# Attention of 16 narrow heads: scores and maxima from one float32r stack in the 64-row shape

## Chip, cores, metric

One core of a Trainium2 chip. The metric is the device time of one execution of the whole program in microseconds, lower is better.

## The reference, cut to what matters

```python
x = x + attn(layernorm(x), Wq, Wk, Wv, Wo)     # x: (4, 1024, 128), 16 heads of 8
x = x + ffn(layernorm(x), wr, br, w1, b1, w2, b2)   # 8 experts, the best one per token

def attn(x):
    q, k, v = (x @ Wq.T), (x @ Wk.T), (x @ Wv.T)       # as (B, S, 16, 8)
    q, k = rope(q), rope(k)
    scores = einsum('bhqd,bhkd->bhqk', q, k) / sqrt(8)
    ctx = einsum('bhqk,bhkd->bhqd', softmax(scores), v)
    return ctx @ Wo.T
```

All is float32. The routing takes an argmax over eight scores, so q and k enter the scores with their full precision.

## The kernel before, in words

The program runs four blocks behind each other, with a barrier of all engines between them: `project_inputs`, `attend`, `route`, `expert_ffn`. The change lies in the first two.

**Projection** (`project_inputs`, L187 to L392), one batch of 1024 rows at a time, b = 0 to 3. VectorE norms the rows (L154 to L184, L308), PE transposes them into `tp_ps` (L374), ScalarE copies them to `xn_t` (L347), PE multiplies by the weights of q and k (L381, f32) and of v (L387). VectorE turns q and k by the rope table into `qk_rot` (L316). A value is then cut into three bf16 pieces whose sum is the value: piece 0 by a cast on VectorE (L320), the rest by a subtraction on POOL (L283), piece 1 by a cast on ScalarE (L358), piece 2 by a second subtraction on POOL (L287). ScalarE copies v from PSUM to `v_stage` (L355) ahead of its two casts, and the casts stand ahead of the next batch's `xn_t`. SP stores the pieces to `q_parts` and `k_parts` in DRAM (L255) and v with a column of ones to `v_ones` (L259). Piece 0 of the next batch waits until the store of this one has landed (`parts_out`, L319), the copies of v until `v_ones` has (L352). After batch 1 is issued, SP loads the first stack of maxima (L268), then goes on with batches 2 and 3. POOL fills rows of ones in the score stacks ahead of batch 0 (L294).

**Attention** (`attend`, L395 to L662), 16 iterations i, each of one batch and four heads j. There are two kinds of product of q and k:

- *maxima*: a query tile of 128 rows times all 1024 keys, in two halves `kh` of 512 columns, into `m_ps` (L604). VectorE takes the greatest value of a row over both halves (L542); the negated maxima, transposed (L548), are the shift of the softmax. Of the nine products of pieces seven are used: 56 rows. `max_q` and `max_k` hold them twice, in rows 0 to 55 and 64 to 119, and the halves `kh` = 0 and 1 are computed in the two row groups. Two buffers of `m_ps`, two banks each.
- *scores*: a key tile of 128 rows times 512 queries, transposed scores into `s_ps` (L623), 72 rows of products and three rows that add the shift in three bf16 pieces: 75 rows, from the stacks `exp_q`, `exp_k`. Three banks of `s_ps`. ScalarE takes the exponential into `probs` (L578), and PE multiplies by v and the column of ones (L634), nine columns of weights for each of four heads, which go to four column groups of one bank `o_ps`.

An iteration has 16 steps t. In step t PE does, in this order (L638 to L651): the four V products of step t, two score tiles, two pairs of maxima halves for the *next* iteration, two score tiles. The score tiles run seven ahead of V (`LEAD`): tile 4t+7+k. Tile n waits until the exponential of tile n-3 has freed its bank (L620). V of step t waits for the four exponentials of the step (L628), and at t = 0 and 8 for the copy of `o_ps` by ScalarE (L568, L631). A pair of maxima waits until the reduction two before it has freed the buffer (L601). Matmuls start in the order in which they are written. Ahead of iteration 0 all 32 pairs of its maxima are computed with nothing beside them (L654), and behind them the first seven score tiles.

POOL cuts the shift into three pieces (L517 to L524), SP stores them to `shift_rows` and loads them into the rows of the stack (`store_shift`, L448 to L456). In iteration i SP issues, in this order (L469 to L487): the second half of the shift of i, 12 loads of the maxima stack of i+2, 6 loads of the score stack and one of v for i+1, the store of the context's first half, the first half of the shift of i+1, the store of the second half. Stacks and v have two buffers each.

## Time and profile before

| | us |
|---|---|
| median of three runs (1031.14, 1033.82, 1033.47) | 1033.47 |
| the profiled execution | 1033.67 |
| its span, first to last instruction | 1030.7 |
| PE busy, share of the span | 87% |
| VectorE (DVE) | 77% |
| ScalarE (ACT) | 62% |
| GpSimd (POOL) | 15% |
| mean granted TensorE clock, share of 2.4 GHz | 0.912 |

PE's matmuls are pipelined and their ends are modelled, so its share says how long it had something in flight, not how well it was used. The shares are averages over four blocks with different limits; the rows below are taken by stage. PEld is TensorE's weight load, which can overlap a matmul; SPq is SyncE's queue, where an issue of a DMA stands with its own time. A row of a timeline merges instructions of the same line that follow each other without a gap (x8), and in brackets stands the engine's idle time ahead of them and what ended it.

### The profile page before, as it was taken

The numbers are of one execution on the slowest core, as the hardware profiler recorded it, in microseconds if no ns is written. First come the engines' busy times: TensorE is split into PE (matmuls) and PEld (weight loads), VectorE is DVE, ScalarE is ACT, GpSimd is POOL, SyncE is SP. The second block draws the span as 40 slices with busy tenths as digits, with TensorE's granted clock in tenths as the row PEclk, the third lists the DMA queues.
The fourth block names the chain that finished last, engine by engine and source line by source line (L and its number), as shares of the span: only waits on it lengthen the run. The fifth ranks groups of instructions, "written<-read, shape, count | busy, mean of one in ns | idle before, by whom it ended". The sixth has DMA issues, their size and how long they took to land. (4 is left out here: it accounts for less than half of the span.)

```text
span 1030.7 us, 20019 instructions
## 1 busy us (share of the span) xinstructions
PE 898.4 (87%) x5185; PEld 297.0 (29%) x5186; DVE 795.6 (77%) x1174; ACT 635.9 (62%) x1212; POOL 153.5 (15%) x274
## 2 busy tenths in 40 slices
PE   4735899999999999999999999999987487369996
PEld 2410122222222222222222222222214476236664
DVE  6929799999999999999999999999901466636664
ACT  1220488888888888888888888888884011023331
POOL 4650000000000000000000000000000143314444
PEclk9765699999999999999999999999997666579999
DMA  4555132241332522414224133252334842322221
GB/s 112 181 168 177 46 97 78 81 124 56 103 96 62 134 60 87 116 54 122 76 80 126 52 104 94 63 134 55 92 119 132 290 135 89 81 51 74 67 68 33
DMA packets 62173, 102.24 MB, mean 99 GB/s; under 512 B 19915, under 2 KB 40782, under 8 KB 55905
## 3 DMA queue, kind: packets, MB, share of 16 engines
q1 hardware_dynamic: 58752, 95.06, 32.4%
q0 software_dynamic: 2816, 6.32, 1.8%
q10 hardware_dynamic: 576, 0.53, 0.2%
q8 instruction: 13, 0.21, 0.1%
q14 instruction: 16, 0.12, 0.0%
HBM read 76.55 MB, written 25.84 MB: 99 GB/s over the span
## 5 line engine op out<-in xcount | busy, mean ns | idle before, releaser
L542 DVE TENSOR_REDUCE neg_max<-m_ps 128x1 f32<-128x1024 f32 x512 | 601.6, 1219 | 59.9 <-PE m_ps L604 58.8
L578 ACT ACTIVATE probs<-s_ps 128x512 f32<-128x512 f32 x1024 | 553.9, 597 | 137.6 <-PE s_ps L623 132.9
L623 PE MATMUL s_ps<-exp_q,exp_k 75*128 75x512 bf16 x1024 | 311.7, 386 | 3.6 <-ACT probs L578 3.6
L634 PE MATMUL o_ps<-probs,v_sb 128*9 128x512 f32 x2048 | 268.6, 596 | 0.9 <-ACT probs L578 0.7
L604 PE MATMUL m_ps<-max_k,max_q 56*128 56x512 bf16 x1024 | 170.9, 398 | 30.2 <-DVE neg_max L542 16.4
L623 PEld LDWEIGHTS s_ps<-exp_q,exp_k 75*128 75x128 bf16 x1024 | 60.3, 97 | 291.0 <-ACT probs L578 288.9
L517 POOL TENSOR_TENSOR neg_pieces<-neg_t,zero_row 128x32 bf16<-128x32 f32 x32 | 8.1, 252 | 632.3 <-DVE neg_t L548 632.3
L604 PEld LDWEIGHTS m_ps<-max_k,max_q 56*128 56x128 bf16 x1024 | 48.8, 93 | 181.1 <-issue 114.9
L1175 DVE TENSOR_TENSOR pre<-h_ps,b_sb 128x512 f32<-128x512 f32 x40 | 27.7, 692 | 46.6 <-PE h_ps L1229 46.6
L634 PEld LDWEIGHTS o_ps<-probs,v_sb 128*9 128x9 f32 x2048 | 30.4, 88 | 106.4 <-ACT probs L578 90.1
L1208 ACT COPY x_t<-xt_ps 128x128 f32<-128x128 f32 x40 | 10.6, 266 | 72.8 <-PE xt_ps L1237 72.8
L1229 PE MATMUL h_ps<-w_sb,x_t 128*128 x80 | 46.5, 664 | 8.2 <-issue 5.8
L1158 POOL DMA_INDIRECT out<-final,row_res x40 | 39.9, 998 | 20.9 <-POOL gate_pool L1155 16.5
L1255 PE MATMUL y_ps<-w_sb,hid_t 128*128 x320 | 42.5, 276 | 0.3 <-issue 0.2
L381 PE MATMUL qk_ps<-xn_t,wqk_sb 128*128 128x512 f32 x32 | 25.9, 985 | 15.4 <-ACT xn_t L347 15.4
L1255 PEld LDWEIGHTS y_ps<-w_sb,hid_t 128*128 128x128 f32 x320 | 38.9, 192 | 0.7 <-issue 0.7
L975 PE MATMUL ct_ps<-ident_sb,raw 128*128 128x128 f32 x128 | 27.0, 399 | 13.6 <-DMA raw<-ctx_raw 9.9
L1215 ACT ACTIVATE hid<-pre 128x512 f32<-128x512 f32 x40 | 25.2, 630 | 21.6 <-DVE pre L1175 21.6
L799 POOL DMA_INDIRECT sorted_rows<-rows,slot x32 | 31.2, 976 | 9.0 <-issue 8.1
L975 PEld LDWEIGHTS ct_ps<-ident_sb,raw 128*128 128x128 f32 x128 | 25.8, 220 | 14.8 <-DMA raw<-ctx_raw 10.2
L812 DVE CAST before_sb<-before_f 128x256 bf16<-128x256 f32 x1 | 0.3, 294 | 37.9 <-PEq L403 37.9
L355 ACT COPY v_stage<-v_ps 128x128 f32<-128x128 f32 x32 | 5.8, 304 | 36.4 <-PE v_ps L387 23.0
(117 smaller groups left out, 497.7 us busy)
## 6 DMA issues: line engine op xcount, KB each, us to landing
max_q<-q_parts SPq DMA_DIRECT2D x68, 192.0 KB
max_k<-k_parts SPq DMA_DIRECT2D x68, 192.0 KB
exp_q<-q_parts SPq DMA_DIRECT2D x48, 192.0 KB
exp_k<-k_parts SPq DMA_DIRECT2D x48, 192.0 KB
ctx_raw<-ctx_sb SPq DMA_DIRECT2D x32, 256.0 KB, 3.3
raw<-ctx_raw SPq DMA_DIRECT2D x8, 1024.0 KB, 6.3
q_parts<-qk_pieces SPq DMA_DIRECT2D x4, 768.0 KB, 3.6
k_parts<-qk_pieces SPq DMA_DIRECT2D x4, 768.0 KB, 3.6
```

Of the source, the lines that this page charges most:

```text
L381: last = nc.tensor.matmul(qk_ps[:, t, h * HALF:(h + 1) * HALF], wqk_sb[:, t, :], xn_t[:, h * HALF:(h + 1) * HALF], start=True, stop=True)
L542: nc.vector.tensor_reduce(neg_max[:, hf, col:col + 1], m_ps[u % 2][:], mybir.AxisListType.XY, ALU.max, negate=True).then_inc(m_free, 1)
L578: nc.scalar.activation(probs[t % 2][:, j, :], s_ps[s_bank(par, n)][:], ACT.Exp, scale=QK_SCALE).then_inc(exp_done, 1)
L604: last = nc.tensor.matmul(m_ps[u % 2][:, kh, :], max_q[par][rows, j, qc * P:(qc + 1) * P], max_k[par][rows, j, kh * HALF:(kh + 1) * HALF], ...
L623: nc.tensor.matmul(s_ps[s_bank(par, n)][:], exp_k[par][0:SCORE_ROWS, j, kc * P:(kc + 1) * P], exp_q[par][0:SCORE_ROWS, j, hf * HALF:(hf + ...
L634: last = nc.tensor.matmul(o_ps[j * QUAD:j * QUAD + VW, :], v_sb[par][:, kc, j, :], probs[t % 2][:, j, :], start=(kc == 0), stop=(kc == TIL ...
L799: nc.gpsimd.indirect_dma_start(sorted_rows, bass.IndirectOffsetOnAxis(ap=slot[h][:, c:c + 1], axis=0), rows[h][:, c, :], None).then_inc(se ...
L975: last = nc.tensor.transpose(ct_ps[:, c * NG + g, :], raw[h][:, g, c * P:(c + 1) * P], ident_sb[:])
L1158: nc.gpsimd.indirect_dma_start(out, bass.IndirectOffsetOnAxis(ap=token, axis=0), final[p][:], None, bounds_check=B * S - 1, oob_is_err=Fal ...
L1175: nc.vector.tensor_tensor(pre[p % 2][:], h_ps[p % 2][:], b1_sb[:, bass.ds(e, 1), :].rearrange("p o f -> p (o f)"), ALU.add).then_inc(pre_r ...
L1229: nc.tensor.matmul(h_ps[p % 2][:], x_t[p][:], w1_sb[:, bass.ds(e, 1), :].rearrange("p o f -> p (o f)"), start=True, stop=True).then_inc(h_ ...
L1255: last = nc.tensor.matmul(y_ps[p % 2][:, 0:D], hid_t[p % 2][:, f, :], w2_sb[:, bass.ds(e, 1), f, :].rearrange("p o d -> p (o d)"), start=( ...
```

## The change

Values of q and k are cut into two pieces of 12 bits instead of three bf16 pieces: the upper by a mask on VectorE, the lower by one subtraction on POOL. Pieces, stacks and the shift are f32 in memory, and the products read them as float32r. All four products of pieces are used, 32 rows, a row of zeros (against a row of ones) makes 33 rows for the maxima, and two rows of shift behind it 35 rows for the scores. Both read the same stack: heads of even number in rows 0 on, heads of odd number in rows 64 on, two pairs of heads behind each other in the free dimension. Stacks and v have three buffers, are loaded together by nine DMAs and two iterations ahead; stacks 0 and 1 are loaded after batch 1 of the projection. The order of PE within a step is new, and so is the order of the maxima ahead of iteration 0. The buffers of `m_ps` and `s_ps` and `LEAD` stay.

```diff
-PIECES = 3
+PIECES = 2
 PRODUCTS = PIECES * PIECES * HD
-SCORE_ROWS = PRODUCTS + PIECES
-MAX_ROWS = (2 * PIECES + 1) * HD
+MAX_ROWS = PRODUCTS + 1
+SCORE_ROWS = MAX_ROWS + PIECES
+HI_MASK = 0xFFFFF000
+SPLIT = 4097.0
+PAIRS = G // 2
+STACKS = 3
...
+def load_stack(sp, q_parts, k_parts, v_ones, i, q_dst, k_dst, v_dst, done):
+
+    for jj in range(2):
+        for a in range(PIECES):
+            row = 64 * jj + a * PIECES * HD
+            rows = slice(row, row + PIECES * HD)
+            q_src = q_parts[a, bass.ds(i, 1), jj].rearrange("o c pr s -> c o (pr s)").to_broadcast([HD, PIECES, PAIRS * S])
+            sp.dma_start(q_dst[rows].rearrange("p pr s -> p (pr s)"), q_src).then_inc(done, 16)
+            k_src = k_parts[:, bass.ds(i, 1), jj].rearrange("b o c pr s -> (o c) b (pr s)")
+            sp.dma_start(k_dst[rows].rearrange("p pr s -> p (pr s)"), k_src).then_inc(done, 16)
+    sp.dma_start(v_dst[:].rearrange("p c j w -> p (c j w)"),
+                 v_ones[bass.ds(i, 1)].rearrange("o p f -> (o p) f")).then_inc(done, 16)
```

Projection:

```diff
 # SP, per batch and tensor
-                    sp.dma_start(parts[:, bass.ds(b * NG, NG)].rearrange("a g c j s -> (g c j) a s"),
-                                 qk_pieces[:, :, t, :]).then_inc(parts_out[t], PARTS)
+                    for a, src in enumerate((qk_hi, qk_lo)):
+                        sp.dma_start(parts[a, bass.ds(b * NG, NG)].rearrange("g jj c pr s -> (g jj c pr) s"),
+                                     src[:, t, :]).then_inc(parts_out[t], 16)
...
-            load_max_stacks(sp, q_parts, k_parts, 0, max_q[0], max_k[0], max_in0)
+            sp.wait_ge(v_out, 16)
+            for i in range(2):
+                load_stack(sp, q_parts, k_parts, v_ones, i, q_st[i], k_st[i], v_sb[i], stack_in[i])
 # POOL
-                    nc.gpsimd.tensor_tensor(qk_rest[:, t, :], qk_rot[:, t, :], qk_pieces[:, 0, t, :],
-                                            ALU.subtract).then_inc(rest_done, 1)
-                for t in range(2):
-                    pool.wait_ge(piece1_done, 2 * b + t + 1)
-                    nc.gpsimd.tensor_tensor(qk_pieces[:, 2, t, :], qk_rest[:, t, :], qk_pieces[:, 1, t, :],
-                                            ALU.subtract).then_inc(piece2_done, 1)
+                    pool.wait_ge(parts_out[t], b * PARTS)
+                    nc.gpsimd.tensor_tensor(qk_lo[:, t, :], qk_rot[:, t, :], qk_hi[:, t, :],
+                                            ALU.subtract).then_inc(lo_done, 1)
...
-            for n, exp_k in enumerate(stacks[3]):
-                nc.gpsimd.memset(exp_k[64:96, :, :], 1.0).then_inc(shift_ones, 1)
-                pool.wait_ge(shift_ones, n + 1)
+            def shift_start(tiles, value, before):
+
+                for n in range(2 * len(tiles)):
+                    row = 64 * (n % 2) + PRODUCTS
+                    nc.gpsimd.memset(tiles[n // 2][row:row + QUAD, :, :], value).then_inc(shift_set, 1)
+                    pool.wait_ge(shift_set, before + n + 1)
+
+            shift_start(q_st[0:1], 0.0, 0)
+            shift_start(k_st, 1.0, 2)
             batch(0)
+            pool.wait_ge(lo_done, 2)
+            shift_start(q_st[1:], 0.0, 8)
 # VectorE
-                    nc.vector.tensor_copy(qk_pieces[:, 0, t, :], qk_rot[:, t, :]).then_inc(piece0_done, 1)
+                    nc.vector.tensor_scalar(qk_hi[:, t, :].bitcast(U32), qk_rot[:, t, :].bitcast(U32), HI_MASK, None,
+                                            ALU.bitwise_and).then_inc(hi_done, 1)
 # ScalarE
-                for t in range(2):
-                    act.wait_ge(rest_done, 2 * b + t + 1)
-                    nc.scalar.copy(qk_pieces[:, 1, t, :], qk_rest[:, t, :]).then_inc(piece1_done, 1)
```

Attention, SP:

```diff
+            for jj in range(2):
+                row = 64 * jj + MAX_ROWS
+                src = shift_rows[hf, :, 0:16].rearrange("a (pr jj c) q -> jj a pr (c q)", pr=PAIRS, jj=2)[jj]
+                sp.dma_start(q_st[r][row:row + PIECES, :, hf * HALF:(hf + 1) * HALF], src).then_inc(shift_in[hf], 16)
...
+            def iteration(i, r, first=False, loads=True, last=False):
+                store_shift(sp, i, 1, r)
+                if loads:
+
+                    n = (r + 2) % STACKS
+                    if not first:
                         sp.wait_ge(pv_done, STEPS * i)
+                    load_stack(sp, q_parts, k_parts, v_ones, i + 2, q_st[n], k_st[n], v_sb[n], stack_in[n])
```

POOL cuts the shift in four operations as before: times 4097, less the value, the difference of both (the upper piece), the value less that. Attention, PE:

```diff
+            def max_half(m, r, hf, u, kh, prev=True):
 
                 qc, j = 4 * hf + u // G, u % G
-                if prev or u >= 2:
+                if kh == 0 and (prev or u >= 2):
 
                     pe.wait_ge(m_free, 2 * M_HALF * m + M_HALF * hf + u - 1)
+                rows = slice(64 * (j % 2), 64 * (j % 2) + MAX_ROWS)
+                inst = nc.tensor.matmul(m_ps[u % 2][:, kh, :], q_st[r][rows, j // 2, qc * P:(qc + 1) * P].bitcast(F32R),
+                                        k_st[r][rows, j // 2, kh * HALF:(kh + 1) * HALF].bitcast(F32R),
+                                        start=True, stop=True)
+                if kh == 1:
+                    inst.then_inc(m_ready, 1)
...
+                rows = slice(64 * (j % 2), 64 * (j % 2) + SCORE_ROWS)
+                nc.tensor.matmul(s_ps[s_bank(r, n)][:], k_st[r][rows, j // 2, kc * P:(kc + 1) * P].bitcast(F32R),
+                                 q_st[r][rows, j // 2, hf * HALF:(hf + 1) * HALF].bitcast(F32R),
                                  start=True, stop=True).then_inc(s_ready, 1)
...
+                    top(0, 0)
+                    score(0)
+                    top(0, 1)
+                    score(1)
+                    score(2)
+                    top(1, 0)
+                    top(1, 1)
+                    score(3)
...
-            for u in range(2 * M_HALF):
-                max_pair(0, 0, u // M_HALF, u % M_HALF, prev=u >= M_HALF)
+            for hf in range(2):
+                for u in range(0, M_HALF, 2):
+                    for kh in range(2):
+                        for n in range(2):
+                            max_half(0, 0, hf, u + n, kh, prev=hf > 0)
```

Here `top(n, kh)` is half `kh` of maxima tile u+n of the next iteration (u = 2 (t mod 8), even), and `score(k)` is score tile 4t+7+k, of head (7+k) mod 4.

## Rows read from the trace of the kernel before

**Rows 1.** Busy time by stage (us, us; busy of each engine; granted clock; DMA).

```profile
78.00:119.00 41.00, 24.47 (x80) 4.25 (x81) 37.26 (x36) 4.82 (x8) 2.11 (x9) 0.50 0.36 110
119.00:744.80 625.80, 625.53 (x3824) 128.48 (x3822) 566.99 (x507) 528.82 (x985) 28.86 (x116) 1.00 0.33 90
744.80:780.00 35.20, 31.42 (x180) 6.40 (x176) 3.55 (x4) 30.89 (x61) 0.99 (x4) 1.00 0.28 87
```

**Rows 2.** Timeline of one step, iteration with maxima (start, duration, engine, line).

```profile
301.61 1.05 PE L634 MATMUL o_ps<-probs,v_sb 128*9 128x512 f32 x8
...
302.59 0.60 PE L623 MATMUL s_ps<-exp_q,exp_k 75*128 75x512 bf16 x2
...
303.01 2.17 ACT L578 ACTIVATE probs<-s_ps 128x512 f32<-128x512 f32 x4 [0.43 <-PE s_ps L623]
...
303.12 0.61 PE L604 MATMUL m_ps<-max_k,max_q 56*128 56x512 bf16 x4
...
303.66 0.61 PE L623 MATMUL s_ps<-exp_q,exp_k 75*128 75x512 bf16 x2
```

**Rows 3.** Timeline of the first maxima, ahead of the first scores.

```profile
97.25 18.14 DVE L542 TENSOR_REDUCE neg_max<-m_ps 128x1 f32<-128x1024 f32 x16
...
98.49 0.61 PE L604 MATMUL m_ps<-max_k,max_q 56*128 56x512 bf16 x2 [0.74 <-DVE neg_max L542]
```

**Rows 4.** Timeline of the last iteration, which has no maxima.

```profile
752.86 2.06 ACT L578 ACTIVATE probs<-s_ps 128x512 f32<-128x512 f32 x4 [0.31 <-PE s_ps L623]
...
753.51 0.39 PE L623 MATMUL s_ps<-exp_q,exp_k 75*128 75x512 bf16 x1 [0.26 <-ACT probs L578]
...
753.83 1.05 PE L634 MATMUL o_ps<-probs,v_sb 128*9 128x512 f32 x8
...
754.81 0.82 PE L623 MATMUL s_ps<-exp_q,exp_k 75*128 75x512 bf16 x3
...
763.34 1.04 PE L634 MATMUL o_ps<-probs,v_sb 128*9 128x512 f32 x8
...
765.96 1.05 PE L634 MATMUL o_ps<-probs,v_sb 128*9 128x512 f32 x8 [0.17 <-ACT ctx_sb L568]
```

**Rows 5.** Groups by line and shape: weight loads (count, busy us, mean ns, idle).

```profile
L623 PEld LDWEIGHTS s_ps<-exp_q,exp_k 75*128 75x128 bf16 x1024 | 60.3, 97 | 291.0 <-ACT probs L578 288.9 <-issue 0.7
...
L1255 PEld LDWEIGHTS y_ps<-w_sb,hid_t 128*128 128x128 f32 x320 | 38.9, 192 | 0.7 <-issue 0.7
...
L1245 PEld LDWEIGHTS ht_ps<-ident_sb,hid 128*128 128x128 f32 x160 | 18.6, 141 | 12.2 <-issue 11.2 <-ACT hid L1215 1.0
```

**Rows 6.** Line L1229 alone: duration ns, least, median, greatest.

```profile
L1229 PE MATMUL h_ps<-w_sb,x_t x80: 592/692/1217, 910.7 to 1018.1; 128*128 x80
```

**Rows 7.** Timeline of the projection, end of batch 1 (27.57: start of its copy).

```profile
27.57 1.00 ACT L347 COPY xn_t<-tp_ps 128x1024 f32<-128x1024 f32 x1
...
37.13 1.45 ACT L355 COPY v_stage<-v_ps 128x128 f32<-128x128 f32 x8 [8.19 <-PE v_ps L387]
...
40.52 1.04 ACT L358 CAST qk_pieces<-qk_rest 128x1024 bf16<-128x1024 f32 x1 [1.00 <-POOL qk_rest L283]
40.56 2.03 DVE L172 TENSOR_SCALAR mv<-mv 128x8 f32<-128x8 f32 x1
41.47 1.01 ACT L347 COPY xn_t<-tp_ps 128x1024 f32<-128x1024 f32 x1
```

**Rows 8.** Timeline of the projection: memsets, first subtraction, one load, batch 3's cast.

```profile
1.10 7.07 POOL L294 MEMSET exp_k<- 32x4096 bf16 x2
...
21.70 2.13 POOL L283 TENSOR_TENSOR qk_rest<-qk_rot,qk_pieces 128x1024 f32<-128x1024 f32 x1 [13.53 <-issue]
...
49.02 0.68 SPq L149 DMA_DIRECT2D max_k<-k_parts  x1
...
66.42 0.69 DVE L320 CAST qk_pieces<-qk_rot 128x1024 bf16<-128x1024 f32 x1 [4.88 <-DMA q_parts<-qk_pieces]
```

**Rows 9.** The stretch 30 to 35 us, which holds three stores (columns as rows 1).

```profile
30.00:35.00 5.00, 5.00 (x7) 1.93 (x7) 4.73 (x14) 0.00 (x0) 0.75 (x1) 0.56 1.03 376
```

More of the change, by code:

```diff
@@ L11 @@
 BF16 = mybir.dt.bfloat16
+F32R = mybir.dt.float32r
 ALU = mybir.AluOpType
@@ L498, in _ @@
                 load_raw(sp, ctx_raw, 0, h, raw, raw_in)
-            iteration(NIT - 1, 1, last=True)
+            iteration(NIT - 2, (NIT - 2) % STACKS, loads=False)
+            iteration(NIT - 1, (NIT - 1) % STACKS, loads=False, last=True)
             sp.wait_ge(route_inputs_in, 16 * len(route_inputs))
@@ L587, in _ @@
             iteration(0, 0, first=True)
-            with act.Fori(0, NIT // 2 - 1) as pair:
-                iteration(2 * pair + 1, 1)
-                iteration(2 * pair + 2, 0)
-            iteration(NIT - 1, 1)
+            with act.Fori(0, NIT // STACKS) as turn:
+                for n in range(1, STACKS + 1):
+                    iteration(STACKS * turn + n, n % STACKS)
             copy_ctx(NIT - 1, 1)
@@ L633, in probs_v, with iteration @@
                 for j in range(G):
-                    last = nc.tensor.matmul(o_ps[j * QUAD:j * QUAD + VW, :], v_sb[par][:, kc, j, :],
+                    last = nc.tensor.matmul(o_ps[j * QUAD:j * QUAD + VW, :], v_sb[r][:, kc, j, :],
                                             probs[t % 2][:, j, :], start=(kc == 0), stop=(kc == TILES - 1))
                 last.then_inc(pv_done, 1)
-            def iteration(i, par, first=False, last=False):
+            def iteration(i, r, loaded, first=False, last=False):
+                nxt = (r + 1) % STACKS
@@ L657, in _ @@
                 score_tile(0, 0, n)
-            iteration(0, 0, first=True)
-            with pe.Fori(0, NIT // 2 - 1) as pair:
-                iteration(2 * pair + 1, 1)
-                iteration(2 * pair + 2, 0)
-            iteration(NIT - 1, 1, last=True)
+            iteration(0, 0, 1, first=True)
+            with pe.Fori(0, (NIT - 1) // STACKS - 1) as turn:
+                for n in range(1, STACKS + 1):
+                    iteration(STACKS * turn + n, n % STACKS, turn + (n + 1) // STACKS + 1)
@@ L665, in load_raw @@
+            for i in range(NIT - STACKS, NIT):
+                iteration(i, i % STACKS, (i + 1) // STACKS + 1, last=i == NIT - 1)
 def load_raw(sp, ctx_raw, b, h, raw, raw_in):
```

187 lines of the change are left out of this document (67 added, 120 removed).

## Prediction

> **What bounds the kernel now.** I first cut the span into stages and asked for each engine's busy time in them [rows 1]. The long stage, 119 to 744.8 us, holds iterations 0 to 14 of attention, each of 16 steps: 625.8 / 240 = 2.607 us a step. PE has no idle time in it, VectorE is busy 567.0 of 625.8 us, ScalarE 528.8. A busy PE is not a PE at its peak, so I read one step in the timeline [rows 2]. PE does the four products with V (301.61), two score tiles (302.59), four half tiles of maxima (303.12), two more score tiles (303.66), and starts over. Two score tiles of 512 columns take 0.60 us with the tail of the last one; at 2.4 GHz (granted clock 1.00 in this stage, rows 1) 512 columns are 0.213 us. So each of the three groups takes 2 x 0.213 us of streaming, the four V products 4 x 0.213 us at once, and each of the four borders between the shapes 128x32, 128-row and 64-row costs what is left: 302.59 - 301.61 = 0.98 = 0.853 + 0.13, 0.53 = 0.427 + 0.10, and so twice more. Streaming 2.13 us, borders 0.44 us, sum 2.59: the order of shapes bounds the step. ScalarE's four exponentials take 2.17 us and then it waits 0.43 us for PE; VectorE's two reductions need 2 x 1.13 us (16 in 18.14, [rows 3]).
>
> What comes next if PE gets shorter? The last iteration shows it, for it has no maxima [rows 4]. Its step is still 2.38 us long, and PE is not full. It is a loop of waits: the exponential starting at 752.86 frees the bank of the score tile at 753.51 (0.65 later), V products follow at 753.83 (0.32: stream and border), the next score tile at 754.81 (0.98), and its exponential 0.42 later, as from 302.59 to 303.01 in rows 2. Sum 2.37 us. The new order keeps every link of that loop.
>
> **The change, part by part.**
>
> *The step.* All score and maxima products stand in the 64-row shape, heads of odd number in the upper row group. Written as slots in which products of different row groups lie side by side: maxima (lower) with score (upper); maxima (lower); score (lower) with score (upper); maxima (upper); maxima (upper) with score (lower). Five slots of 0.216 us instead of six, and two borders instead of four: PE would need 0.98 + 5 x 0.216 + 0.10 = 2.16 us. That such pairs of half tiles overlap is in rows 2: four in 0.61 us, the time of two. VectorE needs 2 x 1.13 = 2.26 us. So neither is the bound, the loop is, with 2.378 us, the distance of V products there (763.34 less 753.83, four steps).
>
> The trace shows no float32r. Streaming: bf16 takes 0.213 us for 512 columns, f32 0.853. The f32 matmul is two instructions of two passes each, halves by halves; the change cuts its values to such halves (12 bits) and multiplies them one by one, so I take one pass, 0.213.
>
> Weight load: both the freed score tile and the first one behind V start on an array with nothing to hide their load, and the load itself carries the wait. In [rows 5] the load of 128 columns takes 97 ns in bf16, 141 ns in f32 where one instruction does it (x160, four in each of 40 tiles), 192 ns where each product is two instructions (x320 for four products in each of 40 tiles). h_ps shows what an exposed one costs [rows 6]: 692 against 592 ns, median against least. So float32r adds between 0 and 0.095 us at each of the two places; I take 141 - 97 = 0.044, as float32r is one instruction per product. Step: 2.378 + 0.088 = 2.466 us. The copy of the context, twice an iteration, holds V products up: 2.62 us between 763.34 and 765.96 instead of 2.38 [rows 4], so 0.24, of which the longer load hides 0.04. Iteration: 16 x 2.466 + 2 x 0.20 = 39.8 us. Before: 625.8 / 15 = 41.7. **15 x 1.9 = 28 us less.** With the ends of the load: 38.5 us (48 less) and 41.4 us (5 less).
>
> The Trainium skill speaks against this term: TensorE: Matmul & The Clock Gate, section on weight-path modes, has fast weight load only for inputs that are not FP32, and its LDWEIGHTS section makes a load one column per 1.2 GHz cycle, 107 ns for 128. If float32r counts as FP32 there, the saving is the small one. The trace agrees for f32 (the 100 ns of rows 6).
>
> *Last iteration.* It has the loop already and gets only the loads: 16 x 0.088 = **1.4 us more** (0 to 3).
>
> *First maxima.* Today reductions run back to back, 16 in 18.14 us, PE always one pair ahead [rows 3]. The new order writes (u, first half), (u+1, first half), (u, second), (u+1, second), and u+1 waits for reduction u-1. So no tile is complete before both buffers are free. VectorE then waits once a pair: from the end of a reduction 0.03 to the load, 0.09 load at the slow clock (0.50 in this stage, rows 1), 0.61 product, 0.05 signal. A pair lasts 1.13 + 1.22 + 0.78 = 3.13 us instead of 2.26: 15 x 0.87 = **13 us more**, 10 if the clock rises. All of it is on the path, since the first scores stand behind these in PE's queue.
>
> *Projection.* A batch lasts 13.9 us (xn_t at 27.57 and 41.47, [rows 7]). Behind the eight copies of V (end 38.6) ScalarE has two casts, the second waiting for POOL, and only then xn_t at 41.47, on which PE waits. The casts go, xn_t can start at 38.6: 2.9 us a batch. VectorE is nearly full as well, but an operation on 8 columns takes 2.03 us in rows 7 while POOL runs its second subtractions, and those go. The mask takes the place of the cast. Three periods of 11 instead of 13.9 would give 9 us. SP's queue: it issues 18 loads for two stacks (2.4 MB) where 12 (1.8 MB) were, at 0.68 us each [rows 8], some 12 us. They start once batch 1's k piece is subtracted and stored: that ends at 40.5 today, where the second cast starts, and two periods of 2.9 less pull it to about 38, so say 39 to 52. Batch 2's stores wait behind these until 52, and the pieces are 1.0 MB instead of 0.77 per tensor. In batch 3 today's cast waits 4.88 us for that store to land [rows 8]. At 376 GB/s, as in the stretch of [rows 9] that holds three stores, the new 2.6 MB take 7 us, behind the rest of the loads up to 11: they land by 59 to 63, and mask, subtraction and issue after it end the block at about 66, instead of 78 where rows 1 are cut. **11 us less** (6 to 14). Memsets: 3.5 us for 4096 bf16 columns [rows 8]; 2048 f32 columns by elements 1.8 us, by bytes 3.5. Eight by elements end at 16, before POOL's first subtraction at 21.70: nothing. By bytes they end at 29, and four more follow: up to 10 us of the 11 lost.
>
> *In the loop besides:* loads are 9 of 1.2 MB an iteration instead of 19 of 3.1, two iterations ahead; nobody waited for them before, nothing gained. The shift is split by four POOL operations as before, and lands by one DMA more (0.3 us of SP); its scores come 15 us later. Nothing.
>
> Sum: -28 + 1 + 13 - 11 = -25. The profiled run took 1033.7 us, span 1030.7, 0.2 above the median: 1008 us.
>
> **Rivals.**
> 1. *The load is as cheap as bf16.* For: nothing but float32r not being f32. Step 2.378. -48 + 0 + 12 - 11: 987 us.
> 2. *The load is that of full f32, but both row groups load at once.* -5 + 3 + 13.5 - 11: 1034 us, no change. The page above makes this case.
> 3. *Slower: the loads queue up.* The new order puts a maxima tile ahead of the score tile that closes the loop. If its load comes first and then the score's, the loop carries one load more: 2.378 + 0.19 + 0.107 = 2.67 us, iteration 43.0, 15 x 1.3 = 20 more, with 3 + 13.5 - 11: 1059 us. It decides once the additions to the loop pass 2.607 - 2.378 = 0.23 us. Against: rows 2, where four half tiles with two loads up front take no longer than two full ones.
> 4. *Slower: float32r in the 64-row shape doesn't overlap, or streams in more than one pass.* Eight slots: 0.98 + 8 x 0.216 + 0.15 = 2.86 us, 15 x 4.1 = 61 more: 1098 us. Two passes would give over 1150. Against: V products in f32 overlap four at a time (rows 2). TensorEngine Tiling, key properties, has tiles load and multiply in parallel, and a change of mode drain the engine; of the latter the 0.10 us borders show the effect, of the former for float32r no row does.
>
> **How the numbers follow.** Forecast 0.30, rival 1 0.22, rival 2 0.18, rival 3 0.14, rival 4 0.16. About 0.3% (3 us) is what a measurement of this kernel can tell. Faster: 0.52 and a third of rival 2: 0.58. Same: the middle of rival 2 and little else, 0.07. Slower: rivals 3, 4 and the rest of 2: 0.35. Range: rival 1 less 3 for a better projection, 984, to rival 3, 1060; rival 4 and some tail are left out. The likeliest case alone: 998 to 1018 (memsets, store queue, load).
>
> **What would show it.** Steps 2.46 us long between V products in the long stage; maxima and score starting within some ns behind V; a load of float32r 141 ns long; four V products still 0.98. First maxima: reductions in pairs with 0.8 us idle before each. The long stage starts about 2 us later than now, the last iteration lasts 1 us more. Wrong if the step is PE streaming without gaps (rival 4), if the score's load starts behind the maxima's by its length (rival 3), or if the projection block ends later than 72.

## The result, and the profile after

| | us |
|---|---|
| kernel before, median of 4 | 1033.45 |
| changed kernel, median of 4 (1424.1 to 1425.9) | 1424.59 |
| ratio, 95% interval | 1.3793 [1.3769, 1.3817] |
| profiled execution of the changed kernel, its span | 1425.91, 1424.1 |

Far slower, and outside the range of 984 to 1060. The first view is again busy time by stage (length, PE, weight loads, VectorE, ScalarE, POOL, granted clock, DMA share, GB/s). The stage of attention with maxima is cut in two, and the last line is most of the last iteration:

```profile
84.00:137.00 53.00, 33.64 (x75) 13.34 (x75) 38.26 (x35) 3.83 (x8) 1.75 (x7) 0.50 0.05 18
137.00:774.00 637.00, 631.23 (x2504) 247.02 (x2496) 371.29 (x331) 346.19 (x644) 19.40 (x78) 0.50 0.12 29
774.00:1131.00 357.00, 353.41 (x1392) 136.53 (x1384) 200.96 (x180) 193.55 (x362) 11.08 (x44) 0.50 0.11 31
1131.00:1193.00 62.00, 52.94 (x182) 18.96 (x182) 4.25 (x21) 25.86 (x49) 0.10 (x1) 0.50 0.20 62
```

The column to read is the seventh: the granted clock is 0.50, that is 1.2 GHz, all through attention, where [rows 1] have 1.00 from 119 us on. PE is busy 631 of 637 us, as before, and it is not let up to 2.4 GHz in attention. Most of the time lost follows from that. One step in the timeline (start, duration, engine, line):

```profile
404.12 0.28 PEld L578 LDWEIGHTS m_ps<-k_st,q_st 33*128 33x128 f32 x1 [1.70 <-DVE neg_max L518]
404.12 0.79 PE L578 MATMUL m_ps<-k_st,q_st 33*128 33x512 f32 x1
...
404.13 0.79 PE L598 MATMUL s_ps<-q_st,k_st 35*128 35x512 f32 x1
...
404.96 0.60 ACT L554 ACTIVATE probs<-s_ps 128x512 f32<-128x512 f32 x1 [1.61 <-PE s_ps L598]
...
405.61 0.79 PE L598 MATMUL s_ps<-q_st,k_st 35*128 35x512 f32 x1
405.81 1.57 ACT L554 ACTIVATE probs<-s_ps 128x512 f32<-128x512 f32 x3 [0.25 <-PE s_ps L598]
...
406.33 1.89 PE L609 MATMUL o_ps<-probs,v_sb 128*9 128x512 f32 x8
...
408.16 0.79 PE L598 MATMUL s_ps<-q_st,k_st 35*128 35x512 f32 x1
```

It is the predicted loop of waits, link by link: score to exponential 0.83 (404.13 to 404.96), exponential to the next score 0.65 (405.61), to V 0.72 (406.33), V to score 1.83 (408.16). Sum 4.03 us, where [rows 4] have 0.42, 0.65, 0.32 and 0.98. The three links that hold a matmul have become about two times as long, ScalarE's has not. Maxima and score start 0.01 us apart, in both row groups.

The prologue. First maxima, VectorE:

```profile
84.70 2.36 DVE L518 TENSOR_REDUCE neg_max<-m_ps 128x1 f32<-128x1024 f32 x2 [0.56 <-PE m_ps L578]
87.95 2.36 DVE L518 TENSOR_REDUCE neg_max<-m_ps 128x1 f32<-128x1024 f32 x2 [0.89 <-PE m_ps L578]
```

Reductions go in pairs 3.25 us apart, against 2.27 back to back in [rows 3]. The projection, by engine:

```profile
31.18 7.44 POOL L269 MEMSET q_st<- 32x2048 f32 x4
```

```profile
32.07 0.94 DVE L159 TENSOR_SCALAR norm_tmp<-norm_tmp 128x8 f32<-128x8 f32 x1
...
33.25 6.03 DVE L288 TENSOR_SCALAR xn<-x_all,mv,rstd 128x128 f32 x8
...
75.03 0.70 DVE L300 TENSOR_SCALAR qk_hi<-qk_rot 128x1024 uint32<-128x1024 uint32 x1 [14.90 <-DMA q_parts<-qk_lo]
```

```profile
48.49 1.16 SPq L123 DMA_DIRECT2D q_st<-q_parts  x1
...
61.47 0.44 SPq L126 DMA_DIRECT2D v_sb<-v_ones  x1
62.34 0.38 SPq L230 DMA_DIRECT2D q_parts<-qk_hi  x1
```

The 18 loads hold SP's queue from 48.5 to 61.9, the stores of batch 2 stand behind them, and batch 3's mask waits 14.9 us for one of these to land. The first reduction starts at 84.70 us against 78.89, 5.8 us later than before, and the projection ends some 11 us behind the 72 us that the prediction named as a sign of being wrong (VectorE's next memset, of the attention block, is at 83.44).

Last, something that [rows 1] had no sign of. Four times, every third iteration, V products come late:

```profile
587.83 1.89 PE L609 MATMUL o_ps<-probs,v_sb 128*9 128x512 f32 x8
...
591.64 1.05 PE L578 MATMUL m_ps<-k_st,q_st 33*128 33x512 f32 x2
595.63 1.90 PE L609 MATMUL o_ps<-probs,v_sb 128*9 128x512 f32 x8 [2.95 <-issue]
```

7.80 us instead of 4.03 (the others 7.45, 7.13, 4.59: 10.8 us too many in all). "issue" says that PE waited for nothing that the profile shows. The change makes the body of the loops on PE and ScalarE three iterations long (three buffers), where it was two. The first three of these places are turns of both loops, the fourth (4.59) is one of ScalarE's loop only.

Against the span before, +393.4 us: first V products at 136.72 instead of 117.04, +19.7; iterations 0 to 14 take 978.9 us instead of 629.7, +349.2; the last one's 15 steps 59.7 instead of 35.6, +24.1; the rest +0.4.

### The profile page after: what moved, and what is told of

The parts are those of the page before. It is cut to its first block and busy times, and to the rows that moved or that the text cites. A ratio compares the mean times of both kernels' runs of the same rounds, so it can differ in the third digit from the quotient of the medians.

```text
span 1424.1 us, 19485 instructions
## 1 busy us (share of the span) xinstructions
PE 1273.4 (89%) x5185; PEld 564.0 (40%) x5186; DVE 801.7 (56%) x1174; ACT 629.1 (44%) x1204; POOL 153.6 (11%) x276
## 3 DMA queue, kind: packets, MB, share of 16 engines
q1 hardware_dynamic: 48096, 64.25, 15.9%
## 5 line engine op out<-in xcount | busy, mean ns | idle before, releaser
L598 PE MATMUL s_ps<-q_st,k_st 35*128 35x512 f32 x1024 | 578.2, 713 | 3.9 <-ACT probs L554 3.9
L578 PE MATMUL m_ps<-k_st,q_st 33*128 33x512 f32 x1024 | 530.6, 673 | 39.6 <-PEq L168 20.5
L609 PE MATMUL o_ps<-probs,v_sb 128*9 128x512 f32 x2048 | 484.8, 1039 | 9.0 <-issue 8.3
L578 PEld LDWEIGHTS m_ps<-k_st,q_st 33*128 33x128 f32 x1024 | 290.8, 318 | 488.2 <-DVE neg_max L518 434.8
L598 PEld LDWEIGHTS s_ps<-q_st,k_st 35*128 35x128 f32 x1024 | 280.5, 307 | 95.0 <-issue 22.1
L493 POOL TENSOR_TENSOR neg_wide<-neg_t,split_by 128x32 f32<-128x32 f32 x32 | 8.0, 251 | 995.3 <-DVE neg_t L524 995.3
L359 PE MATMUL qk_ps<-xn_t,wqk_sb 128*128 128x512 f32 x32 | 20.7, 807 | 9.8 <-ACT xn_t L328 7.2
L1174 DVE COPY hid_t<-ht_ps 128x512 f32<-128x512 f32 x40 | 27.3, 682 | 0.3 <-PE ht_ps L1236 0.3
```

The lines of the kernel that those rows point to most:

```text
L578: inst = nc.tensor.matmul(m_ps[u % 2][:, kh, :], q_st[r][rows, j // 2, qc * P:(qc + 1) * P].bitcast(F32R), k_st[r][rows, j // 2, kh * HALF ...
L598: nc.tensor.matmul(s_ps[s_bank(r, n)][:], k_st[r][rows, j // 2, kc * P:(kc + 1) * P].bitcast(F32R), q_st[r][rows, j // 2, hf * HALF:(hf + ...
L609: last = nc.tensor.matmul(o_ps[j * QUAD:j * QUAD + VW, :], v_sb[r][:, kc, j, :], probs[t % 2][:, j, :], start=(kc == 0), stop=(kc == TILES ...
L1174: nc.vector.tensor_copy(hid_t[p % 2][:], ht_ps[p % 2][:]).then_inc(ht_copied, 1)
```

## The experiments

In each, line numbers and names are those of the changed kernel. Kernels measured together share runs of the kernel before: 1038.6 us beside the first four, 1034.8 beside the next four, 1036.8 and 1033.3 beside the others. Those without an interval are single executions, so differences under 5 us between kernels of different groups rest on the traces alone.

### Why does the clock stay down?

Four kernels, each with one property of the change taken away.

**rows64**, 1073.24 us:

```diff
-                rows = slice(64 * (j % 2), 64 * (j % 2) + MAX_ROWS)
+                rows = slice(64 * (j % 2), 64 * (j % 2) + 64)
...
-                rows = slice(64 * (j % 2), 64 * (j % 2) + SCORE_ROWS)
+                rows = slice(64 * (j % 2), 64 * (j % 2) + 64)
```

The products take all 64 rows of their row group. The added ones of a score are zero times one. The maxima also take the two rows of the shift, which hold that of three iterations earlier: a constant for each query, so the softmax is shifted by another amount and its result stays.

> Changed kernel, but scores and maxima read all 64 rows of their row group instead of 35 and 33; rows 35 to 63 of q are zeros against ones, and the maxima also read the shift left in their rows from three iterations earlier, which changes the maxima. Nothing else differs: same order, same slots, same bytes. Theory A (the clock stays at 1.2 GHz because float32r products with few rows keep too little of the array at work): it rises, granted clock 1.00 in the long stage, steps of about 2.5 us instead of 4.03, some 1050 us in all. Theory B (it is float32r itself, whatever the rows): granted clock 0.50, 4.03 us a step, 1424 us.

**bf16_2** keeps 33 and 35 rows, but its two pieces are bf16 (some 16 bits of q and k instead of 24, half the bytes), 1074.81 us:

```diff
-            def thrice(name, shape):
-                return [of_attention.enter_context(nc.sbuf_tensor(f"{name}{r}", shape, F32)) for r in range(STACKS)]
+            def thrice(name, shape, dt=BF16):
+                return [of_attention.enter_context(nc.sbuf_tensor(f"{name}{r}", shape, dt)) for r in range(STACKS)]
...
-                    nc.vector.tensor_scalar(qk_hi[:, t, :].bitcast(U32), qk_rot[:, t, :].bitcast(U32), HI_MASK, None,
-                                            ALU.bitwise_and).then_inc(hi_done, 1)
+                    nc.vector.tensor_copy(qk_hi[:, t, :], qk_rot[:, t, :]).then_inc(hi_done, 1)
```

> Changed kernel with bf16 in place of float32r: two bf16 pieces, same 33 and 35 rows, same row groups, order and loads; the second piece is only kept to bf16, so the scores have about 16 bits. DMA bytes of the stacks are halved. Theory A (few rows at work): granted clock still 0.50, steps of about 4.0 us less the longer load, 3.9, some 1390 us. Theory B (float32r): granted clock 1.00, steps of 2.4 us, about 1010 to 1020 us.

**rows128**: float32r products over all 128 rows, so without row groups; each sums two heads, and the exponential's scale is cut by 100, so its result is not the reference's. 1175.72 us.

> Changed kernel, but scores and maxima read all 128 rows, so two heads are summed in one score and the exponential's scale is made a hundredth; eight products in a row instead of pairs. Theory A: granted clock 1.00, PE bound: 0.98 + 8 x 0.216 + 0.1 = 2.8 us a step, some 1110 us. Theory B (float32r never counts): 0.50, 12 slots of 0.427 + 0.2 = 5.3 us a step, 1730 us.

**burst**: the change, with twelve f32 products of 128 rows between the first maxima and the first scores. Their results are written over. 1346.08 us:

```diff
+            for n in range(12):
+                nc.tensor.matmul(s_ps[n % SBANKS][:], x_all[:, n, :], x_all[:, 0:4, :], start=True, stop=True)
```

> Changed kernel with twelve f32 products of 128 x 128 x 512 (x_all by itself, into the score banks, overwritten later) ahead of the first scores, 20 us at 1.2 GHz, to lift the clock before iteration 0. Theory A and B: the clock is 1.00 during the burst and some us after it, then 0.50 again, time 1424 + 15. Rival C (the clock only fails to rise at the start, because of the slow first maxima, and would be held once up, as the last iteration of the kernel before holds it with PE idle for a tenth): 1.00 to the end of attention, about 1060 us.

Stages of rows64, of bf16_2, and of burst (columns as above, the clock is the seventh figure):

```profile
120.00:139.00 19.00, 13.97 (x38) 5.88 (x38) 11.62 (x12) 4.15 (x8) 1.01 (x4) 0.50 0.01 2
145.00:310.00 165.00, 160.62 (x984) 67.06 (x976) 146.72 (x132) 131.10 (x254) 8.09 (x32) 0.99 0.17 43
```

```profile
133.00:276.00 143.00, 141.97 (x956) 35.42 (x951) 140.81 (x127) 126.43 (x246) 7.05 (x28) 1.00 0.10 31
280.00:306.00 26.00, 23.08 (x99) 4.18 (x99) 14.44 (x13) 14.10 (x28) 1.00 (x4) 0.50 0.13 39
...
538.00:606.00 68.00, 66.47 (x292) 11.98 (x296) 41.90 (x39) 39.23 (x73) 3.01 (x12) 0.50 0.07 20
```

```profile
138.00:310.00 172.00, 171.47 (x1024) 71.81 (x1022) 146.38 (x131) 134.91 (x262) 7.12 (x28) 1.00 0.17 42
316.00:1080.00 764.00, 752.94 (x2951) 286.86 (x2949) 421.63 (x377) 413.63 (x771) 23.29 (x92) 0.50 0.11 30
```

rows64 takes away 352.7 us of the 393 and differs in nothing but the number of rows: type, order, instructions and the loops are those of the change. So the number of rows decides, and float32r alone is acquitted; rows128 also gets 1.00, at 143 us, with a step of 3.02 us instead of the 2.8 expected. The type has a part too, and neither theory of bf16_2 came as it was put: with the few rows it does get its clock, 11 us after its first V products, loses it at each of the four late V products and is then 20 to 72 us without it, and loses it a fifth time in the last iteration (788.1 us), where no V is late. burst shows both sides: given a clock, the change keeps it for 177 us, and its step is then 2.59 us; it loses it at the first late V (312.1 to 320.0) and does not get it back in attention. The Trainium skill (TensorE: Matmul & The Clock Gate, What's actually happening) says that the clock is set by how busy PE has been lately. If busy is what the profile counts as busy, the trace does not agree: PE is busy 99% of the stage at 0.50 in the change, and 97% at 0.99 in rows64. What the chip goes by instead, no run here measures.

rows64 also prices float32r at the full clock. Its groups by line and shape:

```profile
L598 PEld LDWEIGHTS s_ps<-q_st,k_st 64*128 64x128 f32 x1024 | 170.7, 187 | 112.4 <-ACT probs L554 100.7
L578 PEld LDWEIGHTS m_ps<-k_st,q_st 64*128 64x128 f32 x1024 | 159.0, 194 | 283.2 <-DVE neg_max L518 241.5 <-issue 28.4
```

187 ns a load, 97 in bf16 [rows 5]. A product with nothing in flight ahead of it takes 0.49 to 0.50 us, 0.39 in bf16 [rows 4]:

```profile
316.70 0.49 PE L598 MATMUL s_ps<-q_st,k_st 64*128 64x512 f32 x1
```

The step is 2.593 us: the 2.378 of the loop and two times 0.10 to 0.11. bf16_2, with the same order, has 2.380 while its clock is up.

### Do few rows cost the kernel before its clock too, and are few rows in the scores alone enough?

**before_s35**: the kernel *before*, bf16, scores over the first 35 of their 75 rows (`exp_k[par][0:35, ...]`, `exp_q[par][0:35, ...]`), so five of the nine products of pieces and two pieces of the shift are left out. 1033.84 us. **max64**: first64 (below) with 64 rows in the maxima and 35 in the scores. 1073.65 us.

> The kernel before, with its three bf16 pieces, its order and its shapes, but its scores take only the first 35 of their 75 rows (they leave out five of the nine products of pieces and two pieces of the shift, so the result is off). [...] Theory A (few rows make a product count less for the clock): the maxima have 56 rows and V 128, so the clock may still rise; if it does the time is that of the kernel before, 1031 to 1037, and shows that the shape and the number of rows alone cost nothing. If it does not rise, the step is near 2.607 x 2 less what was waiting for ScalarE, over 4 us, total over 1300. I take the first with 0.7: bf16_2, with 33 and 35 rows in all its products of scores and maxima, did get its clock back, after 20 to 72 us.

> first64 (float32r, no loop on PE), but only the maxima take all 64 rows; the scores are back at 35 rows as in the change. The result is that of first64. Theory A (both kinds at 33 and 35 rows are too little to lift the clock, rows decide): with the half of the products at 64 rows the clock either rises within some 10 us of the first V products as in first64, total 1051 to 1060, step 2.59, or stays at 0.50, step 4.03, total about 1395. I take the first with 0.5. In both cases a step at granted clock 1.00 is 2.59 long, since the number of rows does not change the length of a load or a product (183 to 187 ns and 0.39 in rows64).

Stages of before_s35, then of max64:

```profile
120.00:158.00 38.00, 38.00 (x137) 7.27 (x138) 20.65 (x19) 19.30 (x37) 0.99 (x4) 0.50 0.33 91
162.00:740.00 578.00, 567.00 (x3672) 137.56 (x3668) 544.49 (x488) 497.01 (x946) 27.75 (x112) 1.00 0.33 91
766.00:782.00 16.00, 16.00 (x57) 2.10 (x49) 0.00 (x0) 8.29 (x17) 0.00 (x0) 0.50 0.00 0
```

```profile
138.00:294.00 156.00, 155.48 (x961) 65.25 (x959) 142.25 (x128) 127.24 (x247) 7.06 (x28) 1.00 0.16 40
...
790.00:826.00 36.00, 33.47 (x106) 7.98 (x106) 0.00 (x0) 18.92 (x38) 0.00 (x0) 0.50 0.02 8
```

The effect is not peculiar to this change. With fewer rows in the scores only, the kernel before gets its clock 43 us after the first V products instead of 2.7 (119.7 less 117.04), at steps of 4.49 us until then, and loses it in the last iteration, where only scores and V are left, with PE busy all the time. The expected 1031 to 1037 was met because three things cancel that the expectation didn't name: the ten steps up to the rise, nine of them of 4.49 us, cost 17 us, the last iteration costs 6, and a score of 35 rows now starts beside a maxima product of the other row group, where a score of 75 rows had to stand alone:

```profile
303.83 0.39 PE L623 MATMUL s_ps<-exp_q,exp_k 35*128 35x512 bf16 x1
303.84 0.39 PE L604 MATMUL m_ps<-max_k,max_q 56*128 56x512 bf16 x1
```

That shortens the mean step from 2.618 to 2.520, 22 us over 230 steps. max64 lies between rows64's kind and the change: clock at 137.9, lost for 3 to 10 us at each late V, lost until the end of attention in the last iteration, whose steps are 4.03. So it took 1073.65 us and not the 1051 to 1060 expected.

### The late V products

**unroll64** and **burst_unroll** are rows64 and burst with the loop on PE written out as straight code. 1058.76 and 1270.90 us:

```diff
-            with pe.Fori(0, (NIT - 1) // STACKS - 1) as turn:
+            for turn in range((NIT - 1) // STACKS - 1):
```

> rows64 with the turns of PE's loop written out (iterations 1 to 12), nothing else. In rows64, as in the changed kernel, PE stands still for some 5 us at each return of this loop (V products 7.5 to 7.8 us apart instead of 2.59), three times, and then runs at 1.2 GHz for a step. Theory D (PE's instructions have to be loaded anew after the jump back, as the body of three iterations is long): no such gaps, 3 x (5.1 + 1.1) = 19 us less, about 1054 us. Rival E (the gaps are waits for a stack or a shift): they stay, 1073 us.

> burst (the changed kernel's 33 and 35 rows, with twelve full f32 products ahead of the first scores) with PE's loop written out. In burst the clock stayed at 1.00 from 137 to 314 us and fell at the first gap of the loop, never to rise. Theory F (few rows can hold the clock but not lift it, so one gap loses it for good): granted clock 1.00 until the end of attention, steps of 2.59, about 1066 us. Rival A (it would have fallen by itself before long): 0.50 again, some time after 314 us, 1250 us or more.

rows64 has V products 7.74, 7.50, 7.82 and 4.25 us apart at the turns; unroll64 has none over 4.45, and is 14.5 us shorter. But four of 4.3 to 4.45 us remain, each 2.593 with a pause of 1.8, again one every third iteration. ScalarE, at one of them in unroll64:

```profile
300.74 0.60 ACT L554 ACTIVATE probs<-s_ps 128x512 f32<-128x512 f32 x1 [0.53 <-PE s_ps L598]
303.56 2.07 ACT L554 ACTIVATE probs<-s_ps 128x512 f32<-128x512 f32 x4 [2.22 <-PE o_ps L609]
```

The exponentials that open ScalarE's turn start 2.22 us after the one before, where ScalarE otherwise waits some 0.5 us a step. The view names V as releaser, but they need V of one step further back, and that had ended. In burst_unroll the clock survives the first such pause (313.3, V 4.34 apart), and falls at 444.8, right behind the second (440.2, 4.41):

```profile
318.00:436.00 118.00, 117.64 (x730) 49.16 (x722) 107.51 (x97) 96.30 (x187) 6.06 (x24) 1.00 0.19 47
446.00:1000.00 554.00, 551.67 (x2162) 211.16 (x2159) 305.06 (x273) 303.13 (x565) 17.11 (x68) 0.50 0.11 30
```

From there each step costs 1.44 us more, and the clock does not come back in attention. Neither expectation held as it was put: the time, 1270.90 us, lies in rival A's range and not near 1066, and the clock had stayed for 307 us and through one pause. That the second pause took it is likely by the moment, as at the first late V of burst and all four of bf16_2, but not shown: the change was not run with the burst and both loops written out, and before_s35, max64 and bf16_2 lose their clock in the last iteration with no late V. **best_r**, below, writes ScalarE's loop out too, and all four pauses go.

### The prologue

**first64** is unroll64 with the first maxima in the order of before (both halves of a tile one behind the other), 1050.68 us. **late_load** is first64 with the loads of the second stack moved from between batches 1 and 2 to the start of attention, 1037.61 us. **late_both** is late_load with POOL's last four memsets behind batch 2 instead of batch 0, 1033.04 us.

```diff
-                for u in range(0, M_HALF, 2):
+                for u in range(M_HALF):
                     for kh in range(2):
-                        for n in range(2):
-                            max_half(0, 0, hf, u + n, kh, prev=hf > 0)
+                        max_half(0, 0, hf, u, kh, prev=hf > 0)
...
-            for i in range(2):
-                load_stack(sp, q_parts, k_parts, v_ones, i, q_st[i], k_st[i], v_sb[i], stack_in[i])
+            load_stack(sp, q_parts, k_parts, v_ones, 0, q_st[0], k_st[0], v_sb[0], stack_in[0])
...
-            shift_start(q_st[1:], 0.0, 8)
-            with pool.Fori(1, B) as b:
-                batch(b)
+            batch(1)
+            batch(2)
+            pool.wait_ge(lo_done, 6)
+            shift_start(q_st[1:], 0.0, 8)
+            batch(3)
```

> unroll64 with the first maxima in the order of the kernel before: both halves of a tile, then the next tile. Theory of the prediction (the new order leaves VectorE idle once a pair): first to last of the 32 reductions in 40 us instead of 51, since the two halves of a tile now stand in one row group, 0.165 + 2 x 0.427 us at 1.2 GHz, and just miss 1.13; 11 us less than unroll64, 1043 us. Rival: the first maxima are limited elsewhere (stack loads, slow product) and nothing changes.

> The kernel of first64, with one thing moved: the nine loads of the second stack are issued at the start of the attention block, ahead of the first store of shift rows, and not between batches 1 and 2 of the projection. First reduction in first64 at 84.3 us, after a mask of batch 3 that waited 14.5 us for the stores of batch 2, which were issued from 62.32, behind 18 loads of 0.7 us. Theory (the queue of loads holds the stores up): nine loads end at 55.7, the stores of batch 2 are issued by 58, the mask of batch 3 waits 5 us or less, first reduction at 74 to 77, total 1041 to 1044. Rival (bandwidth, or the memory traffic itself, makes the stores late): the mask waits over 10 us, first reduction not before 80, total 1047 or more. The second stack is wanted about 40 us after the first reduction; if its load is late there, a gap shows at the second iteration.

> late_load, and the four memsets of the shift rows of the other two stacks stand behind POOL's subtractions of batch 2 instead of behind those of batch 0. In first64 the eight normalisations of batch 2 (VectorE, 128x128) take 6.03 us beside these memsets and 2.14 us without, and an operation on 8 columns 0.94 against 0.17. Theory (POOL's memsets slow VectorE): both go back to 2.14 and 0.17, batch 2 is 4 us earlier, first reduction 3 to 5 us before that of late_load, at 70 to 73, total 1037 to 1040. Rival (the wait of POOL's queue or the copies of V set the batch): the normalisation is short, but the batch is not earlier, total as late_load.

First maxima of first64, then VectorE in the projection of late_both:

```profile
86.84 2.36 DVE L518 TENSOR_REDUCE neg_max<-m_ps 128x1 f32<-128x1024 f32 x2 [0.18 <-PE m_ps L578]
89.38 2.36 DVE L518 TENSOR_REDUCE neg_max<-m_ps 128x1 f32<-128x1024 f32 x2 [0.18 <-PE m_ps L578]
```

```profile
32.47 2.14 DVE L289 TENSOR_SCALAR xn<-x_all,mv,rstd 128x128 f32 x8
...
60.37 0.69 DVE L301 TENSOR_SCALAR qk_hi<-qk_rot 128x1024 uint32<-128x1024 uint32 x1 [4.98 <-DMA q_parts<-qk_lo]
...
70.01 2.36 DVE L520 TENSOR_REDUCE neg_max<-m_ps 128x1 f32<-128x1024 f32 x2 [0.56 <-PE m_ps L580]
```

Pairs are 2.53 instead of 3.25 us apart (unroll64), and the stretch from the first to the 33rd reduction falls from 55.1 to 45.1 us (the total by 8.1). With nine loads fewer in SP's queue the mask waits 5.02 us instead of 14.50, and the first reduction moves from 84.3 to 74.9. Of these 9.4 us 6.2 are the queue (the stores are issued from 56.2 instead of 62.3), and some 3 the traffic: the store that the mask waits for lands 8.5 us after its issue instead of 11.7, behind half as many loads. With POOL silent the eight normalisations take 2.14 instead of 6.03 us, first reduction 70.0. The three mechanisms held in the main, the second beside a part of its rival; the totals missed what was expected, 1050.7 for 1043, 1037.6 for 1041 to 1044, 1033.0 for 1037 to 1040. Of the 13.1 us of late_load 9.9 are there when the last V products start (791.5 against 801.3), the other 3 lie in the blocks behind attention and stay unexplained.

### Does the order pay at all once these are gone?

**best_r** is late_both, and **best16b** the same edits on **best16** (bf16_2 with 64 rows, PE's loop written out, first maxima as before; 985.65 us); both with ScalarE's loop written out:

```diff
-            with act.Fori(0, NIT // STACKS) as turn:
+            for turn in range(NIT // STACKS):
```

> bf16_2 with all three changes: 64 rows read, PE's loop written out, first maxima in the old order. Two bf16 pieces instead of three or of two float32r pieces, so about 16 bits of q and k; the shift rows likewise. Theory: clock 1.00 throughout, load as cheap as bf16, so the loop of waits at 2.38 us a step: 113 + 15 x 38.5 + 38 + 248 behind attention: about 977 us. If the load were not what separates bf16 from float32r: 2.59 a step, 1030 us.

> late_both with the loop of ScalarE written out as well. In late_both the V products are 1.2 to 1.9 us late five times, at the turns of ScalarE's loop of three iterations, behind an exponential that starts with ScalarE idle for 2.3 us and all it needs there. Theory (fetching the code at the loop's turn): the five gaps of 4.3 to 4.5 us between V products are gone, 5 x 1.75 = 9 us less, and the clock does not dip at 409 us (another 1 us): 1023 us where late_both took 1033, 1.0 to 1.3% under the kernel before. Rival (the pause comes with ScalarE's first exponential of a stack, from the stack's load or from the counters, and not from the loop): 1032 to 1034. A part of it can stay: straight code has to be fetched too, and if that takes pauses of its own, they are spread and shorter.

> best16 (two bf16 pieces, which keep some 16 bits of q and k instead of 24, 64 rows, no loop on PE, first maxima in the old order) with the three edits of best_r: second stack loaded from the attention block, memsets of its and the third stack behind batch 2, ScalarE's loop written out. best16 took 985.65. Its first reduction is at 73.0 already; its loads and pieces have half the bytes, so the stores of batch 2 are less late: I take 4 us from the two prologue edits (0 to 9). The loop of ScalarE shows four gaps of 4.4 us and one of 3.5 against 2.38: 5 x 1.9 = 9 us less, one dip of the clock less (1). 971 us, 6.2% under the kernel before. Rival (pauses not from the loop): 981.

| | median us | ratio to before, 95% |
|---|---|---|
| best_r (float32r) | 1026.64 | 0.9926 [0.9903, 0.9948] |
| best16b (bf16, some 16 bits of q and k) | 969.50 | 0.9380 [0.9344, 0.9417] |

Their stages of attention:

```profile
116.00:778.00 662.00, 653.43 (x4001) 269.40 (x4001) 570.71 (x510) 545.34 (x1047) 30.28 (x120) 1.00 0.17 45
```

```profile
111.00:724.00 613.00, 599.45 (x4009) 147.69 (x4001) 567.97 (x510) 540.04 (x1047) 30.03 (x120) 1.00 0.11 35
```

The clock is 1.00 without a dip, and no V products are over 2.8 us apart behind the first step. So ScalarE's pauses came from its loop's turn; there were four and not five as counted in the expectations, and first to last V products take 666.5 us instead of 673.6 in late_both. best16, expected at 977 us, took 985.65 with four V products late by some 2 us each; best16b has none late. best_r is 0.7% under the kernel before, which is little but clear of the noise, and it lies in the prologue: its first V products start at 111.9 instead of 117.0, 5.1 us earlier, of 5.3 us between the spans. Its mean step is 2.611 against 2.618, and its last iteration takes 2.9 us more. best16b has the loop of waits bare, 2.379 in most steps. It carries less of q and k than the reference, so it is a measurement of the order and no replacement; and both read the old shift in their maxima, which a kernel for use would clear. That wasn't tried.

## Why the prediction was wrong

**The step that failed** is the one that reads the long stage's durations off rows at granted clock 1.00 [rows 1, 2, 4] and carries them over: "at 2.4 GHz (granted clock 1.00 in this stage, rows 1)". The clock was taken for a property of the stage. It follows from what PE does there, and the change takes away rows: a score product drives 35 instead of 75, a maxima product 33 instead of 56. None of the four rivals had it, so the range had no room for it either. rows64 puts it at 352.7 us of the 393.4. The 40.7 us that rows64 still has over the kernel before are 18.7 ahead of the first V products, 19.0 in iterations 0 to 14 and 2.9 in the last, and they come from the terms below.

By its own steps:

- *The loop of waits bounds the step; the order keeps every link.* Held at both clocks: 4.03 us at 0.50, 2.380 in bf16_2 at 1.00.
- *Float32r streams once, both row groups load and multiply together.* Held: pairs start 0.01 us apart; rivals 3 and 4 don't occur.
- *Load, 2 x 0.044.* Too small. It is 0.10 at each place at 1.00 (rows64), 0.165 at 0.50 (0.79 against 0.63). That is rival 2's load. The prediction had cited the Trainium skill (TensorE: Matmul & The Clock Gate) for a fast weight load only for inputs that are not FP32; the trace agrees if float32r counts as FP32, 187 ns against 97. The 107 ns for 128 columns that it cited from there are not the length of a float32r load, though near the 0.10 us that are exposed. So even at the full clock the step is 2.593, with the copies 2.611 on the mean (best_r) where before has 2.618, and the term of -28 is -2.
- *Last iteration, +1.4.* +24.1, by the clock.
- *First maxima, +13.* A pair 3.25 instead of 3.13 us, 15 x 0.98 = 14.7; the load at the slow clock takes 0.165 and not 0.09.
- *Projection, -11.* It became +5.8. POOL's memsets cost what "by elements" said, 1.85 us each, and end at 15.9. Priced at nothing was what stands beside them: VectorE's normalisation in batches 0 and 2 takes 4.65 and 6.03 us instead of 2.14. The first `xn_t` starts 4.1 us later than before, and without the later four memsets (late_both) the loads start 4.7 us earlier: together most of the way from the predicted 39 to 48.5 us. The 18 loads moved the stores behind them from 52 to 62.3, and these landed 12 us after issue instead of 7. With the second stack's loads and the last four memsets moved the term is -8.9 (70.0 against 78.9).
- *In the loop besides: nothing.* DMA traffic falls from 102.2 to 72.2 MB and nobody gains by it, as said. But the loops' bodies grew to three iterations, which the prediction passed over: the late V products add up to 10.8 us in the change, and PE's loop alone cost 14.5 in rows64, where each turn also cost some clock.

## What to carry to other kernels

Before a change makes matmuls narrower in rows, ask whether the stage keeps its clock, and look at the granted clock before any duration: durations taken from rows at 2.4 GHz hold only there, and filling a product up with zero rows may be worth more than the rows saved. Count the body of a hand-made loop when buffers go from two to three, since a turn that stalls for some microseconds also puts the clock at risk. Work that is moved to POOL or into SP's queue is priced by what stands beside or behind it, and not by its own length.

## What the runs showed of the hardware

| kernel | type, rows of maxima and scores | first V, us | clock 1.00 from |
|---|---|---|---|
| before | bf16, 56 and 75 | 117.0 | 119.7 |
| first64 | float32r, 64 and 64 | 126.3 | 132.0 |
| max64 | float32r, 64 and 35 | 126.1 | 137.9 |
| bf16_2 | bf16, 33 and 35 | 122.0 | 132.8, five times lost |
| before_s35 | bf16, 56 and 35 | 117.1 | 160.5 |
| the change | float32r, 33 and 35 | 136.7 | never in attention |

- A kernel can keep PE busy for 1000 us (99% of 137 to 1131 us) and stay at 1.2 GHz. In this table rows explain most; the order of V, scores and maxima differs too between before_s35 and bf16_2, and why float32r with few rows stays down where bf16 with few rows rises is open.
- POOL's memset of 2048 f32 columns (1.86 us) holds up VectorE's 128x128 normalisation on SBUF: eight take 6.03 us with four memsets beside, 2.14 alone. In batch 2 the transposes that follow these operations on PE come in pairs 1.9 us apart (34.97, 36.86, 38.75 in first64), the length of one memset. Not every operation is held up: of those on 8 columns beside the first of these memsets in the change, one took 0.94 us (32.07) and the others 0.17 to 0.20 as alone. The Trainium skill (SBUF — State Buffer, SBUF: two separate sides) describes a port pair that VectorE and POOL hold in turn for a whole instruction; the trace agrees for the operations that were held up.
- A loop of three iterations' code stalls PE some 5 us (rows64) and ScalarE 1.8 us at its turn; straight code and the loop of two iterations in the kernel before do not. The queue of instruction transfers moves 0.77 MB in the change and 0.21 before:

```profile
q8 instruction: 47, 0.77, 0.2%
```

  The times of these transfers say more. In the kernel before none of them falls between 245 and 740 us, though its loops turn five times there. In the change they come some 27 us apart, and at each of the three stalls of PE one falls into it and one 3 us later (592.7 and 596.1 around the V products at 595.63). Another queue of instruction transfers, q14, has three within 4 us at each pause of ScalarE (300.4, 301.7 and 304.0 in unroll64) and none there in best_r. Written-out code is transferred as well, all the time (31 of q8 from 120 to 770 us in best_r), and PE does not stall. So the wait for code behind the jump back is well supported; shown by edits is that the stalls go with the loops.
- A float32r load takes 187 ns at 2.4 GHz and some 310 at 1.2 GHz, also over 33 rows, and its exposed part is 0.10 us (0.165 at 1.2 GHz) where no product is in flight ahead of it.
